# Gate logits with the high and low parts of the weights in one 16-column operand, folded by a product

### What is the reference?

```python
logits = xt.astype(jnp.float32) @ wg.astype(jnp.float32)     # xt (2048, 256), wg (256, 8)
scores = jax.nn.softmax(logits, axis=-1)
gvals, gidx = jax.lax.top_k(scores, K)                       # K = 2
gvals = gvals / jnp.clip(gvals.sum(-1, keepdims=True), EPS)
...                                                          # places in the experts' queues
h = jax.nn.gelu(jnp.einsum('ecd,edh->ech', disp, w1) + b1[:, None, :], approximate=False)
y = jnp.einsum('ech,ehd->ecd', h, w2) + b2[:, None, :]
```

### What does the change do?

The high and the low parts of the gate weights lie side by side in one tensor. One product of 16 stationary columns with the high part of x gives high x high in rows 0 to 7 and low x high in rows 8 to 15; a second product of the first 8 columns adds high x rest to rows 0 to 7. ScalarE copies 16 rows. In place of the transposes stand plain fp32 products with a (16, 8) matrix of two identities one below the other, which turn and add the two halves. GpSimd makes this matrix once at the start.

```diff
-        wg_hi = sb("wg_hi", [P, KD, NE], F32R)
-        wg_lo = sb("wg_lo", [P, KD, NE], F32R)
+        wg_parts = sb("wg_parts", [P, KD, 2 * NE], F32R)
+        fold = sb("fold", [2 * NE, NE])
...
             pool.wait_ge(consts_made, 7)
+            pool.tensor_tensor(fold[:, :], ident[0:2 * NE, 0:NE], ident[0:2 * NE, NE:2 * NE], ALU.add).then_inc(fold_made, 1)
...
-                act.activation(lgT[0:NE, :], T[0:NE, 0, :], ACT.Copy).then_inc(lgT_copied, 1)
+                act.activation(lgT[0:2 * NE, :], T[0:2 * NE, 0, :], ACT.Copy).then_inc(lgT_copied, 1)
...
                 for k in range(KD):
-                    ins = split_mm(T[0:NE, 0, :], (wg_hi[:, k, :], wg_lo[:, k, :]), xT(r, k), k == 0, k == KD - 1)
+                    x_high, x_rest = xT(r, k)
+                    pe.matmul(T[0:2 * NE, 0, :], wg_parts[:, k, :], x_high, start=(k == 0), stop=False, skip_group_check=True)
+                    ins = pe.matmul(T[0:NE, 0, :], wg_parts[:, k, 0:NE], x_rest, start=False, stop=(k == KD - 1),
+                                    skip_group_check=True)
...
                 pe.wait_ge(lgT_copied, c + 1)
+                pe.wait_ge(fold_made, 1)
                 for i in range(4):
-                    ins = pe.transpose(LG[:, i, :], lgT[0:NE, P * i:P * i + P], ident[0:NE, 0:NE])
+                    ins = pe.matmul(LG[:, i, :], lgT[0:2 * NE, P * i:P * i + P], fold[:, :], start=True, stop=True)
```

More of the change, by code:

```diff
@@ L362, in flamingo_gated_two_layers @@
         lg_added = sem("lg_added")
+        fold_made = sem("fold_made")
         lgT_ready = sem("lgT_ready")
@@ L1084, in split_gate @@
                 dve.wait_ge(wg_ready, 2)
-                link(dve.tensor_copy(wg_hi[:, :, :], wg_raw[:, :, :]))
-                dve.tensor_tensor(wg_lo[:, :, :], wg_raw[:, :, :], wg_hi[:, :, :].bitcast(F32),
+                link(dve.tensor_copy(wg_parts[:, :, 0:NE], wg_raw[:, :, :]))
+                dve.tensor_tensor(wg_parts[:, :, NE:2 * NE], wg_raw[:, :, :], wg_parts[:, :, 0:NE].bitcast(F32),
                                   ALU.subtract).then_inc(wg_ready, 1)
```

### Where does the old version spend its time?

How to read it: one execution, slowest core, us unless ns; L and a number is a source line. 1 busy time by engine, 2 the same in 40 slices (tenths; PEclk the granted TensorE clock), 3 DMA queues, 4 the chain that set the end, 5 groups by cost and what they waited for, 6 DMA issues and landing times.

```text
span 487.7 us, 8582 instructions
## 1 busy us (share of the span) xinstructions
PE 452.7 (93%) x3226; PEld 396.6 (81%) x3226; DVE 368.8 (76%) x742; ACT 258.7 (53%) x417; POOL 155.6 (32%) x126
## 2 busy tenths in 40 slices
PE   6999999899998899999998599999999999999991
PEld 4777689798897787888887279989999999999991
DVE  4699998898988978899898955685757575757441
ACT  2668898797865574656564133453434444442220
POOL 3364100010202411424213173224363544545153
PEclk9999999999999999999999799999999999999997
DMA  7413100000000101312215431244363736461041
GB/s 236 146 59 68 60 1 2 0 1 1 1 0 1 36 10 45 112 62 87 72 61 158 143 89 44 23 137 131 98 163 99 186 88 189 97 164 20 4 48 16
DMA packets 37135, 36.06 MB, mean 74 GB/s; under 512 B 6442, under 2 KB 35942, under 8 KB 36966
## 3 DMA queue, kind: packets, MB, share of 16 engines
q1 hardware_dynamic: 30633, 27.65, 17.7%
q0 software_dynamic: 6144, 7.66, 9.3%
q10 hardware_dynamic: 317, 0.21, 0.2%
HBM read 27.69 MB, written 8.39 MB: 74 GB/s over the span
## 4 chain that ended last, share of the span: by engine, by line
PE 68%; DVE 19%; issue 8%; ACT 2%; DMA 1%; POOL 1%; ACTq 0%; DVEq 0%; POOLq 0%
PE PS L1500 16%; PE PS L1502 16%; PE PS L1501 16%; PE PS L1914 6%; PE PS L1860 3%; DVE tmp L1153 2%; PE PS L1520 2%; PE PS L1925 2%; DVE tmp L1165 2%; DVE hT_lo L1173 2%; DVE nmaxC L1193 2%; DVE xn L1031 2%; PE PS L1771 1%; DMA tmp<-in_L_xattn_Wk 1%; DVE tmp L1196 1%
## 5 line engine op out<-in xcount | busy, mean ns | idle before, releaser
L1500 PE MATMUL PS<-w_hi,hT_hi 128*128 128x256 f32 x384 | 110.0, 286 | 0.9 <-DVE hT_lo L1173 0.6
L1502 PE MATMUL PS<-w_hi,hT_lo 128*128 128x256 f32 x384 | 108.6, 283 | 0.0
L1501 PE MATMUL PS<-w_lo,hT_hi 128*128 128x256 f32 x384 | 108.6, 283 | 0.0
L975 ACT ACTIVATE tmp<-PS,biasT 128x512 f32<-128x512 f32 (+1 forms) x80 | 43.7, 600 | 112.2 <-PE PS L1502 112.2
L683 POOL DMA_INDIRECT out<-tmp,dst_idx x32 | 55.8, 1743 | 99.7 <-DVE tmp L1456 93.0
L1500 PE MATMUL PS<-xT_hi,w_hi 128*128 128x512 f32 (+1 forms) x224 | 81.6, 364 | 1.1 <-DVE xT_lo L1039 1.1
L1501 PE MATMUL PS<-xT_lo,w_hi 128*128 128x512 f32 (+1 forms) x224 | 80.8, 361 | 0.0
L1502 PE MATMUL PS<-xT_hi,w_lo 128*128 128x512 f32 (+1 forms) x224 | 80.4, 359 | 0.0
L1500 PEld LDWEIGHTS PS<-w_hi,hT_hi 128*128 128x128 f32 x384 | 73.5, 191 | 3.1 <-DVE hT_lo L1173 1.4
L1501 PEld LDWEIGHTS PS<-w_lo,hT_hi 128*128 128x128 f32 x384 | 73.6, 192 | 1.0
L1502 PEld LDWEIGHTS PS<-w_hi,hT_lo 128*128 128x128 f32 x384 | 73.5, 191 | 0.0
(11 more groups left out here) (257 smaller groups left out, 827.2 us busy)
## 6 DMA issues: line engine op xcount, KB each, us to landing
w_raw<-in_L_ffn_w SPq DMA_DIRECT2D x72, 256.0 KB
residual<-in_x SPq DMA_DIRECT2D x4, 512.0 KB, 5.4
out<-residual SPq DMA_DIRECT2D x3, 512.0 KB, 4.4
normed_rows<-xn SPq DMA_DIRECT2D x3, 512.0 KB, 3.3
kv<-in_L_ffn_b SPq DMA_DIRECT2D x1, 1024.0 KB, 6.9
tmp<-in_L_xattn_Wq SPq DMA_DIRECT2D x2, 256.0 KB, 5.6
out<-residual SPq DMA_DIRECT2D x2, 256.0 KB, 4.5
normed_rows<-xn SPq DMA_DIRECT2D x2, 256.0 KB, 3.5
```

The costliest lines, as they stand in the source:

```text
L975: act.activation(gD[:, G % 2, f, 0:P * n], H[:, G % 2, f, 0:P * n], ACT.Gelu, bias=biasT[:, col:col + 1]).then_inc(e_gelu, 1)
L1500: pe.matmul(o, lh, rh, start=start, stop=False, skip_group_check=skip)
L1501: pe.matmul(o, lh, rl, start=False, stop=False, skip_group_check=skip)
L1502: return pe.matmul(o, ll, rh, start=False, stop=stop, skip_group_check=skip)
```

### How long did it take before?

| | before |
|---|---|
| median of 3 runs | 488.97 us (488.79 to 489.85) |
| profiled execution | 489.46 us, span 487.7 us |
| mean granted TensorE clock | 0.987 |
| TensorE matmul busy | 452.7 us (93%) |
| TensorE weight load busy | 396.6 us (81%) |
| VectorE busy | 368.8 us (76%) |
| ScalarE busy | 258.7 us (53%) |
| GpSimd busy | 155.6 us (32%) |

### What was predicted before the run?

The prediction took TensorE to lead most of the second attention's chain: 488.97 us, less 1.88 us for the removed columns, plus 0.6 us for the longer fold in the first and last chunk, gives 487.7 us, range 486.8 to 488.9.

### Faster or slower?

About level: a run takes 0.2% less time than it did.

With the change the kernel takes 487.62 us (median of 8 runs, 487.59 to 488.59) against 488.73 us for the kernel before (median of 8 runs, 488.35 to 489.85). The ratio is 0.998, 95% interval 0.9971 to 0.9989, so the kernel is faster by 0.1 to 0.3%. That interval holds the forecast's own bound of 0.2%, so it doesn't decide on which side of the bound the change lies.

What follows compares the result with a forecast made beforehand.

Steps and rivals of the forecast that it cites:

- the forecast's own bound of 0.2%: Whole kernel: 0.98 us divides faster from the same; chances 0.56 faster, 0.37 the same, 0.07 slower.
- The place and the bound: Second attention, logits computed once per 512-token chunk: TensorE is most of the chain that ended last, at full granted clock.
- The columns: Logits products in each of four chunks: six 512-column products become four, 0.47 us off the path each, 1.88 us.
- The fold: Turning the logits: eight fp32 records at 0.6 to 0.8 us replace four transposes at 0.34 us, per chunk.
- Where the fold counts: First and last chunk, where the transposes stand on the chain: about 2 x 0.3 = 0.6 us comes back.
- The slack that it named for the second and third chunk: Behind the output product VectorE leads and reads the logits later; 1.4 us of slack swallows the longer fold.
- The sum of the forecast: Whole kernel: 488.97 - 1.88 + 0.6 = 487.7 us, and nothing later gives the gain back.
- The way to the other side: Fold on the path in all four chunks at 0.9 us: costs 2.2 us against 1.88, 489.3 us; slower had chance 0.07.

### Why the time came as forecast and the sum behind it did not

The main cause of the measured gain is that TensorE executes four 512-column products a chunk and not six: a kernel with this part of the change alone passes through the attention 1.15 us faster (1.14 us in a second trace). The median of that kernel's 24 times, 488.51 us, doesn't show it, since more of its executions meet a lower clock (in the one traced, near 30 us, ahead of this stage); its lowest time, 487.15 us, is 0.89 us below that of the kernel before. The longer fold gives back 0.66 us of the 1.15 (a kernel with the fold's products alone), all in the last chunk. Together the change gains 0.49 us within the attention in one trace and 0.53 us in a second: nothing in the first chunk, 0.46 us in the second (two products at 0.23 us), 0.20 us in the third, and a loss of 0.18 us in the last, where the fold takes 0.64 us longer and the columns 0.47 us less. The lowest of 20 times (487.48 us) is 0.56 us below the lowest of 66 of the kernel before (488.04 us).

- **The place and the bound.** The forecast was that TensorE leads through the second attention and that what comes off its chain comes off the time. That was right for the second chunk, for the columns of the last, and for the fold of the last. It was wrong for the first and half wrong for the third. In the second the chain passes to VectorE behind the output product, and VectorE started its part earlier by all that TensorE had gained.
- **The columns, forecast at four times 0.47 us, 1.88 us.** The size of one was right: four products of 0.23 us stand where six stood. What reached the end was 1.15 and 1.14 us in two executions of a kernel with the columns alone. In the first chunk all of it turns into a wait: TensorE waited 1.62 us ahead of the next chunk's turns before the change, 2.08 us with the columns alone and 1.44 us with the whole change. The chain of the kernel before (start us, us, what), and then its timeline (start us, us, engine, line):

```profile
167.48 0.89 PE PS L1925 x4
168.37 1.62 issue
169.99 0.63 PE PS L1533 x4
```

```profile
168.01 1.28 DVE L1180 SCALAR_TENSOR_TENSOR residual<-xn,small,residual 128x1024 f32<-128x1024 int32 x1
169.20 0.68 DVE L1046 TENSOR_TENSOR xT_lo<-PS,xT_hi 128x512 fp32r<-128x512 f32 x1
169.99 0.63 PE L1533 MATMUL PS<-ident,xn 128*128 128x128 f32 x4 [1.62 <-issue]
```

The profile names nothing for the wait, but the kernel does: the turns may start only when VectorE has read the bank of the previous ones, which is its line 1046 (`xlo_ready`). In the kernel before, with the columns alone, with the fold alone and in both traces of the whole change, the turns start 0.78 to 0.79 us behind the start of that instruction. VectorE has no room to do it earlier, as it is busy 7.29 of the 7.50 us from 162.5 to 170 us. The step that failed is the reading of the chain: it showed TensorE on both sides of that wait, and the forecast took the stretch ahead of it as TensorE's. A wait of 1.62 us named "issue" in the middle of TensorE's chain was the sign that another engine may set the pace there. In the third chunk the gain stops at 0.20 us, as VectorE was only so far behind. The changed kernel's chain (start us, us, what) leaves TensorE there behind the output product, and before the change it stayed on TensorE from 193.80 to 214.20 us, past the columns of this chunk:

```profile
205.73 0.90 PE PS L1931 x4
...
206.69 0.37 issue
207.06 0.15 DVE tmp L1252
207.21 0.66 DVE st L1006 x2
207.87 0.28 DVE tmp L1271 x4
...
209.56 0.81 DVE nmaxC L1195
```

- **The fold, forecast at 0.6 to 0.8 us in place of 0.34.** It takes 0.98 us, 0.122 us a record on the chain and not 0.10. The estimate came from eight records of another small product of 8 columns, by their first and last start. On the chain of the kernel before those eight took 0.79 us. In both groups the records behind the second start 0.11 us apart, so the size of one record was nearly right, and the rest lies where the group begins. With the fold's products alone in the old kernel (8 rows) it is 0.98 us too, so neither the 16 rows nor the wider copy costs anything. By the Trainium skill (FP8 and Floating Point Precision, TensorE Precision Notes) a true fp32 product makes four passes through the array. For a large one the trace agrees: the two products of 264 columns behind each tile (line 1925) leave four records and take 0.89 us on the chain, and 4 x 264 columns at 2.4 GHz are 0.44 us each, an estimate. With 8 columns the same estimate is 0.013 us a product, and its two records still take 0.24 us. So a record of few columns has a floor, and what sets it no run here shows. The rows differ from the transposes' in two things: eight records in place of four, and weight loads of 187 ns against 136 ns.
- **Where the fold counts.** The forecast put it on the path in the first and the last chunk, 2 x 0.3 us. It counts in the last alone, +0.63 us in the kernel with only the fold changed, and 0 in the first three. So the forecast 0.6 us and the true 0.63 us agree by two errors against each other: half the places, twice the size. The slack that it named for the second and third chunk is real.
- **The size.** The sum of the forecast was -1.3 us, the traces' -0.5 us; the term that was off is the columns, 1.88 us forecast and 1.15 us measured. The medians gave -1.11 us in the first set of runs and -0.65 us in the second. The time of 487.62 us therefore agrees with the forecast of 487.7 us more closely than its reasons do, and part of that is luck: the forecast started from 488.97 us, the median of three, and eight times of the same kernel gave 488.73 us. By the bound of 0.2% (0.98 us) the first set lies above and the second below, so these runs don't decide between "faster" and "the same". What lies between 0.5 us and the medians is how often an execution meets a delay away from the logits: 17 of 20 times lie within 0.5 us of the lowest with the change, and 37 of 66 without it. One such delay is seen in a trace of the kernel before (1.1 us on ScalarE, from 290 us on), and none in the two traces of the changed one. What they cost is not settled by a median either: the kernel before, run again unchanged beside itself, had 488.63 us against 488.31 us. Whether the change makes the delays rarer by itself, or by where its instructions fall, stays open; the operation for the doubled identity alone does not (488.60 us against 488.31 us), and the columns alone make them more frequent (6 of 24 times within 0.5 us of the lowest).
- **The way to the other side** was the fold on the path in all four chunks at 0.9 us, 489.3 us. Its price was nearly right (0.98 us), its condition false: in three of four chunks the longer fold fell into slack.

### What carries over to other kernels?

When two engines take turns on the chain, cost a removed instruction at each of its places: ahead of a wait of its engine for the other it only lengthens that wait (1.62 to 2.08 us in the first chunk), and where the chain then passes to the other engine it is worth at most what that engine is behind (0.20 of 0.47 us in the third). A small transpose is dearer as a plain fp32 product (0.98 us against 0.34 us for four of 128 columns by 8), so a fold that merges two operands should stand where TensorE has slack; here the columns alone saved 1.15 us and the fold gave 0.66 back. The Trainium skill (Perfetto Trace Analysis, Transposes) says to use the transpose and not a standard matmul for what is logically a transpose, and the two traces here agree. For effects of half a microsecond, compare the offsets of the same instructions across the stage and run the old kernel once more as a control, as the medians carry about as much chance (488.63 against 488.31 us for the same kernel).

### What did the runs show of the hardware that was not expected?

- Four plain fp32 products of 8 columns (eight records) took 0.98 us on the chain, with 8 rows as with 16, and four transposes of the same data 0.34 us. The weight loads took 181 to 187 ns and 133 to 138 ns. Eight plain fp32 records of 136 columns take about as long as eight of 8 columns (2.32 us for twenty, 0.116 us each).
- Single executions lose 1 to 2 us in single places: 1.9 us in the first 16 us, 0.63 of it in eight transposes (1.92 instead of 1.29 us, at a granted clock of 1.00 in both traces); 1.7 us near 30 us, where the granted clock was 0.66 instead of 1.00; and 1.1 us near 295 us, where ScalarE started two pairs of activations 0.6 and 1.7 us late, though TensorE's products ran on time.
- A kernel can have the lowest time of all and no better median: the one with the columns alone had 487.15 us as its lowest and 488.51 us as the median of 24 times, against 488.04 and 488.41 us for the kernel before. Its mean granted clock was 0.984 or less in 17 of 24 executions, and that of the kernel before in 7 of 58.
